# An attention and feed-forward kernel on one core: the opening written in another order, and the third tile of the probabilities transposed ahead of the first value product

## The edit

The opening is spread over steps -1, 0 and 1 in another order, one operation of it is merged, and in every step with `prev` two calls on PE change places.

- ACT: in place of splitting x 1 to 7 in a row, it splits x 1; then x 2 in step -1 behind the squares of the queries; then x 3 to 7 at the end of step -1.
- DVE: two operations on the angles become one. The low part of x 1 and the key's rope table stand behind the rope of the queries of step -1. `opening` is replaced by `late_x` and `masks`: x 2 and three masks ahead of the scaling of the key in step -1, five masks at the end of step -1, x 3 to 5 at the end of step 0, x 6 and 7 in step 1 as before.
- POOL: the gather of batch 1 moves from ahead of step -1 to behind `rms` of step -1.
- Raw x of batch 1 has a place of its own, `x_second`, where `oT` lies later. PE waits for each batch's `x_lo` by itself.
- PE: `turn_probs(n0, 2, cur)` stands ahead of `values(n0, 0)`.

```diff
+        x_second = at("x_second", 185.75, [P, KC, P])
-        x_raw = [q1[:, :, :], q2[:, :, :]] + ...
+        x_raw = [q1[:, :, :], x_second[:, :, :]] + ...
@@ gpsimd, step
                     pool.tensor_tensor(rms[:, d, :], msq[:, d, :], neg_half[:, :], ALU.pow).then_inc(z.rms_ready, 1)
+                if n.k < 0:
+                    gather(Step(None, 1))
...
             gather(Step(None, 0))
-            gather(Step(None, 1))
             run(pool, step)
@@ scalar
-            for b in range(1, NB):
-                x_hi(b)
+            x_hi(1)
@@ scalar, step: behind the squares of qs
+                    if n.k < 0:
+                        x_hi(2)
@@ scalar, step: behind the copy of the cached keys
+                if n.k < 0:
+                    for b in range(3, NB):
+                        x_hi(b)
@@ vector
-            def opening(n):
-                for b in ((), (2, 3, 4, 5), (6, 7))[n.k + 1]:
+            def late_x(batches):
+                for b in batches:
                     dve.wait_ge(z.x_hi, b + 1)
                     split_x(b)
-                if n.k < 1:
-                    for c in (range(0, 2), range(2, NB))[n.k + 1]:
-                        last = dve.tensor_scalar(mask[:, c, :], key_no, len_f[:, c:c + 1], MASKED, ALU.is_ge, ALU.mult)
-                    link(last)
+            def masks(batches):
+                for c in batches:
+                    last = dve.tensor_scalar(mask[:, c, :], key_no, len_f[:, c:c + 1], MASKED, ALU.is_ge, ALU.mult)
+                link(last)
...
-            link(dve.tensor_scalar(turn, ang, float(1 / (2 * np.pi)), None, ALU.mult))
-            link(dve.tensor_scalar(turn, turn, ROUND, None, ALU.add))
+            link(dve.tensor_scalar(turn, ang, float(1 / (2 * np.pi)), ROUND, ALU.mult, ALU.add))
...
-            dve.wait_ge(z.x_hi, 2)
-            split_x(1)
             dve.wait_ge(z.wkv_hi, 2)
             dve.tensor_tensor(wkv[:, 1, :, :], wkv_raw[:, :, :], wkv[:, 0, :, :].bitcast(F32), ALU.subtract).then_inc(z.wkv_lo, 2)
-            rope_table(kA, kB, kw)
@@ vector, step: behind top(n, 0)
-                if n.it is None and n.k == 1:
-                    opening(n)
+                if n.k == 1:
+                    late_x((6, 7))
@@ vector, step: behind the rope of the queries
+                if n.k < 0:
+                    dve.wait_ge(z.x_hi, 2)
+                    split_x(1)
+                    rope_table(kA, kB, kw)
@@ vector, step: behind the rope of the key, ahead of its scaling by rms
+                if n.k < 0:
+                    late_x((2,))
+                    masks(range(0, 3))
@@ vector, step: at its end
-                if n.it is None and n.k <= 0:
-                    opening(n)
+                if n.k < 0:
+                    masks(range(3, NB))
+                if n.k == 0:
+                    late_x((3, 4, 5))
@@ tensor, step
-                    if n.it is None and n.k + 1 <= 3:
-                        pe.wait_ge(z.x_lo, n.k + 2 if n.k + 1 < 3 else NB)
+                    if n.k + 1 < NB:
+                        pe.wait_ge(z.x_lo, n.k + 2)
...
                 if prev:
+                    turn_probs(n0, 2, cur)
                     values(n0, 0)
-                    turn_probs(n0, 2, cur)
                     values(n0, 1)
```

More of the change, by code:

```diff
@@ L424, in program @@
         key_no = prob[:, 1, 1, 0:KEYS // 2].bitcast(FP16)
-        x_raw = [q1[:, :, :], q2[:, :, :]] + [prob[:, 1, r, 0:HID].rearrange("p (k n) -> p k n", k=KC) for r in (2, 3)]             + [wo_raw[:, r, :].rearrange("p (k n) -> p k n", k=KC) for r in range(REP)]
+        x_raw = [q1[:, :, :], x_second[:, :, :]] + [prob[:, 1, r, 0:HID].rearrange("p (k n) -> p k n", k=KC) for r in (2, 3)]             + [wo_raw[:, r, :].rearrange("p (k n) -> p k n", k=KC) for r in range(REP)]
         ysb, zsb = stage[:, 0, :], stage[:, 1, :]
```

## The program it belongs to

```python
q = rmsnorm(x @ Wq.T) ; k = rmsnorm(x @ Wk.T) ; v = x @ Wv.T     # 32, 8 and 8 heads of 128
q, k = rope(q, pos), rope(k, pos)                                # pos = cache_seqlens + token
kc, vc = k_cache[block_table], v_cache[block_table]              # 512 cached keys a batch
scores = q @ concat(kc, k).T * SCALE ; scores[cached key >= cache_seqlens] = -1e30
x = x + quantised_ffn(softmax(scores) @ concat(vc, v) @ Wo)      # then three more layers
```

## Baseline

| | us |
|---|---|
| median of 3 runs (lowest, highest) | 1437.95 (1437.33, 1438.58) |
| the profiled execution | 1439.96 |
| its span from first to last instruction | 1438.2 |
| PE busy | 1385.8 |
| DVE busy | 1155.2 |
| ACT busy | 943.8 |
| POOL busy | 643.7 |
| mean granted TensorE clock, as a share | 0.986 |

### One profiled run, no edit

The page is one execution under the profiler, slowest core; times in us unless marked ns, Lnnn a source line. Parts: engine busy times, 40 slices in busy tenths (PEclk is TensorE's granted clock), DMA queues, the critical chain, the costliest instruction groups (busy, mean ns, idle before and its releaser), DMA issues.

```text
span 1438.2 us, 24191 instructions
## 1 busy us (share of the span) xinstructions
PE 1385.8 (96%) x8130; PEld 1193.7 (83%) x8130; DVE 1155.2 (80%) x2776; ACT 943.8 (66%) x2344; POOL 643.7 (45%) x725
## 2 busy tenths in 40 slices
PE   4899999999999999999999999999999898999998
PEld 4788888888888888888888888888888665788876
DVE  6888888888888788888888888888989758788853
ACT  5777777877787777777877788777767434232221
POOL 5544553545464546453644465436542123224201
PEclk9999999999999999999999999999999999999998
DMA  4310211121121112111201121101101352011100
GB/s 147 127 48 30 74 60 31 32 72 60 33 71 39 61 35 74 30 60 30 74 31 59 31 78 41 59 31 60 30 30 52 124 201 88 31 59 45 45 8 23
DMA packets 25500, 83.09 MB, mean 58 GB/s; under 512 B 7184, under 2 KB 8080, under 8 KB 21152
## 3 DMA queue, kind: packets, MB, share of 16 engines
q0 software_dynamic: 13600, 42.48, 9.3%
q1 hardware_dynamic: 11152, 38.90, 7.8%
q10 hardware_dynamic: 624, 0.15, 0.0%
HBM read 79.41 MB, written 2.10 MB: 57 GB/s over the span
## 4 chain that ended last, share of the span: by engine, by line
PE 80%; DVE 11%; ACT 3%; issue 3%; POOL 3%; DMA 0%; DVEq 0%; SPq 0%; POOLq 0%; ACTq 0%
PE M L1625 16%; PE O L1680 13%; PE S L1645 13%; PE M L1887 12%; PE T L1667 8%; PE S L1625 7%; PE T L1975 2%; POOL kv_raw L553 2%; PE T L1964 1%; DVE pT L1091 1%; DVE prob L1101 1%; PE T L1625 1%; PE S L1632 1%; ACT pT L706 1%; PE O L1625 1%
## 5 line engine op out<-in xcount | busy, mean ns | idle before, releaser
L553 POOL DMA_INDIRECT kv_raw<-in_kv,rows x256 | 268.7, 1050 | 125.9 <-issue 63.6
L1101 DVE CUSTOM_DVE_ANT_0 prob<-S,mask,rms 128x640 f32<-128x640 f32 x256 | 225.7, 882 | 109.7 <-PE S L1645 107.9
L1645 PE MATMUL S<-kT,qT 128*128 128x320 f32 x1536 | 273.8, 314 | 1.4 <-DVE qT L1446 1.3
L1645 PEld LDWEIGHTS S<-kT,qT 128*128 128x128 f32 x1536 | 241.9, 189 | 19.7 <-DVE qT L1446 1.9
L620 POOL TENSOR_TENSOR vc<-kv_raw,vc 128x512 fp32r<-128x512 f32 x64 | 82.9, 1296 | 381.8 <-ACT vc L878 381.8
L1680 PE MATMUL O<-pT,vc 128*128 128x512 f32 x768 | 242.3, 424 | 8.3 <-DVE pT L1091 7.9
L706 ACT ACTIVATE pT<-T 128x512 fp32r<-128x512 f32 x320 | 187.3, 585 | 93.9 <-PE T L1667 93.8
L1091 DVE TENSOR_TENSOR pT<-T,pT 128x512 fp32r<-128x512 f32 x320 | 219.8, 687 | 24.6 <-ACT pT L706 23.8
L1887 PE MATMUL M<-wq,xT 128*128 128x512 f32 x768 | 206.7, 416 | 17.7 <-DVE wq L1032 12.7
L731 ACT ACTIVATE prob<-prob,nbias 128x640 f32<-128x640 f32 x256 | 211.6, 826 | 16.6 <-DVE nbias L1101 9.3
L1667 PE MATMUL T<-ident,prob 128*128 128x128 f32 x1280 | 192.8, 274 | 2.8 <-DVE prob L1115 2.8
(11 more groups left out here) (294 smaller groups left out, 2341.8 us busy)
## 6 DMA issues: line engine op xcount, KB each, us to landing
wq_raw<-in_wq SPq DMA_DIRECT2D x8, 1024.0 KB, 4.8
wo_raw<-in_wo SPq DMA_DIRECT2D x8, 1024.0 KB, 4.9
wkv_raw<-in_wkv SPq DMA_DIRECT2D x8, 512.0 KB, 3.3
kv_raw<-in_kv,rows POOLq DMA_INDIRECT x256, 3.0
w_raw<-in_w SPq DMA_DIRECT2D x2, 1024.0 KB, 6.8
res<-in_x SPq DMA_DIRECT2D x8, 256.0 KB, 3.5
we_raw<-in_we SPq DMA_DIRECT2D x2, 1024.0 KB, 5.9
out_x<-osb SPq DMA_DIRECT2D x8, 256.0 KB, 3.0
```

The lines of the kernel that those rows point to most:

```text
L553: pool.indirect_dma_start(kv_raw[:, n.par, t, :], None, io["kv"], bass.IndirectOffsetOnAxis(ap=rows[:, n.c, t:t + 1], axis=0))\
L1101: dve.tensor_tensor_reduce(prob[:, n.par, h, :].rearrange("p (a k) -> p a k", a=2), S[:, h % 2, :, 0:HALF], mask[:, n.c, :].rearrange("p ( ...
L1645: ins = pe.matmul(S[:, h % 2, half, 0:HALF], qT[:, a, h * P:(h + 1) * P], kT[:, b, half * HALF:(half + 1) * HALF], start=(a == 0 and b == ...
```

## Measured

The edit hardly moved the run time (-0.20%).

The changed kernel takes 1436.24 us in the median of 18 runs (1432.65 to 1437.96); the kernel before took 1438.30 beside it (18 runs, 1437.33 to 1440.68). The ratio is 0.9980, 95% interval 0.9974 to 0.9987: a gain, at the edge of the 0.2% that a measurement of this kernel can tell. Forecast were 1433.8 and a gain of 4.2.

The account below looks back on a forecast made before the run. PE's work was taken to bound steps 2 to 62, with gaps mainly in the opening. Terms of 2.9 and 1.3 us there plus 0 for the exchange, 4.2 in all, took the median from 1437.95 to 1433.8; range 1431.8 to 1437.0.

Parts of the forecast that it names:

- the second rival: Opening's gain does not reach the end, since step 1 lacks something that has not moved: 1437.4 us, chance 0.08.
- Term B: Opening, up to the scaling of the key in step 0 on DVE: starts 1.3 us earlier, POOL arriving last.
- fifth case: Key and value product at full clock, Term B 2.1 us: 1433.0 us, counted within the forecast's 0.56.
- The first rival: POOL's four moved gathers slowed by DVE to 1.55 us each, leaving a gain of 2.2: 1435.7 us, chance 0.22.
- Term A: From step 0's key scaling to step 1's first `top`: 2.9 us shorter, mostly DVE splits and masks moved away.
- The third rival: Exchange on PE shortens waits for `pT` tiles, half of 6.9 us, 3.4 more gained: 1430.4 us, chance 0.07.
- The fourth rival: Exchange on PE releases tile 2's copy on ACT later, 0.1 us a step: 1440.0 us, chance 0.07.

Follow-up runs that it names:

- the filled kernel: Changed kernel plus 25 matmuls on PE that nothing reads, in the opening's idle time: 1434.85 us, ratio 0.9972 to the kernel before.
- the exchange alone: Kernel before with only tile 2's transposes put ahead of value product 0, opening untouched: 1437.69 us, ratio 0.9991.
- the opening alone: Changed kernel with value product 0 again ahead of tile 2's transposes, as in the kernel before: 1437.07 us, ratio 0.9990.
- the filled kernel before: Kernel before plus 36 matmuls on PE that nothing reads, in the opening's idle time: 1442.02 us, ratio 1.0022.
- the second exchange: Changed kernel with tile 3's transposes also put ahead of the second value product: 1441.68 us, ratio 1.0016 to the kernel before.

## Afterwards

### Why the prediction was right or wrong

**The mechanism of the opening.** `qs` near 17.2, the product near 18.3, `rms` near 24, L1498 near 38.5 and the `top` near 44.7 were forecast; 17.01, 18.70, 23.43, 38.06 and 45.05 came, and the projection no longer waits for `xT`. With the gathers or the masks put back, time comes back at the place that the prediction names. The gain also reaches the steps behind, against the second rival: over three profiles of before and four of the changed kernel the first `top` of step 1 comes 3.0 us sooner in the mean, that of step 2 still 2.8.

**Term B: the size right, a step wrong.** The prediction kept 2.93 us for the key and value product. It took 1.67, which was its fifth case. The first `rms` so ended 0.5 sooner than forecast (23.43 against 23.9), the one of step 0 0.8 sooner (37.72 against 38.5), and L1507 did not wait for it as forecast. Of these 0.8, 0.3 is a slip in the prediction's sum: 23.9 + 5.4 is 29.3 and not 29.6. In the first profile B is 1.81; over the three profiles of before (39.68 in the mean) and the four of the changed kernel (38.30) it is 1.4, against 1.3 forecast, because in two of the four the half speed came back at the scores of step 0, and 0.16 of it is an earlier landing of the first input. That the size came out is luck: a product faster than forecast, and scores that gave part of it back.

The first rival, gathers slowed by DVE, did not happen: the four moved ones took 1.03, 1.20, 0.98 and 0.96 beside splits and masks.

**Term A: the step that failed.** Forecast 2.9 us. By the table it is 9.00 - 6.99 = 2.0 in the two first profiles, and 9.22 - 7.60 = 1.6 in the mean over three and four. Two prices were missing.

The first is on DVE. The sum took every DVE row at its duration of before. But with the projection's first half earlier, PE, ACT and POOL come to `vc` earlier, and POOL's 1.34 us now lie over L1117, which ends 0.36 behind `vc`: 1.38 instead of 0.55, 0.83 more ahead of `qT`, and 1.37 in the three other profiles of the changed kernel. The timeline of the kernel before has the two in the other order:

```profile
45.98 0.55 DVE L1115 TENSOR_SCALAR prob<-prob,rsum 128x640 f32<-128x640 f32 x1
...
46.26 1.41 POOL L620 TENSOR_TENSOR vc<-kv_raw,vc 128x512 fp32r<-128x512 f32 x1 [6.51 <-ACT vc L878]
```

That L1117 is on the path shows in the wait of 0.82 for `qT`, and in the filled kernel, where all of PE's work was done earlier and the wait grew to 2.08. The masks show the same price twice more (2.88 instead of 1.86, with `vc` for 1.33 and 1.39). The trace of the kernel before already held it, in rows that the prediction did not read: at 281.77 us L1115 took 0.80, with a subtraction of `wq` on POOL from 281.48 to 282.21, and at 62.05 it took 1.06 behind two of `wo`. At 281.77 too it ended 0.36 behind POOL's operation. The Trainium skill (SBUF — State Buffer, SBUF: two separate sides) has a rule for this: GpSimd shares a pair of ports with a VectorE operation that is in a two-port mode or has two SBUF inputs, by an exclusive lock, so that whichever starts first has the pair for its whole instruction and the other is blocked. These rows agree, 1.38 and 0.80 against 0.55; that L1117 runs in such a mode, no row shows. Another row differs from the rule: at 38.99 in the kernel before L1115 took 0.55 with POOL's `rms`, on 128x5 elements, from 38.55 to 39.75, so not every operation of POOL costs this price. The prediction weighed DVE against POOL for the gathers alone, and not for two plain operations that the change brings together.

The second is the clock. The prediction took half speed of the projection as a property of that instruction: 2.93, because the row says so. It is one of the execution. In the opening PE falls idle at several places, and stretches at 1.2 GHz begin behind them, by the trace's record of the clock at 22.9 and 39.9 us in the first profile and at 28.1 and 41.7 in the fourth; what falls into them runs slowly. Filling the idle time moved the stretch and did not remove it. In three of the four profiles of the changed kernel it covers step 1's scores, for 0.81 each: 0.6 in the mean. The Trainium skill (TensorE: Matmul & The Clock Gate, Part 1: The HAM clock gate) says that the count of slow matmuls at a start changes from run to run of one kernel. The four profiles agree, with these scores at 1.14 in one and at 1.97 in three.

Taken off the forecast, 2.9 - 0.83 - 0.6 is 1.5, close to the 1.6 measured. A and B together gave 3.0 us at the first `top` (48.90 against 45.90 in the mean) where 4.2 were forecast.

**The exchange: 0 forecast, a little more found.** From first `top` of step 2 to first `top` of step 58, four profiles without it took 966.84 to 967.26, and five of the changed kernel or the exchange alone 965.40 to 965.84: 1.4 us between the means. A plain step, from its first projection matmul to the next step's, takes 17.133 before and 17.097 after, each the mean of 40 steps. The prediction said that a difference over 0.03 would show it wrong, and 0.036 is that; the whole came out just past its bounds of 1.2 us. The third rival's cause, fewer waits for `pT`, is not the reason: 7.6 us in 11 waits, 6.9 in 10 before. The exchanged pieces themselves (key and value product, two value products, transposes) changed by 0.002 us. The rest is spread over scores and output products that nobody moved, some thousandths each. Why, these runs do not show. In the profiles the exchange brings more: step 58 takes 21.03 to 21.06 us in the three of before and in that of the opening alone, with a stretch at 1.2 GHz (it begins at 1047.6 in the first profile of before), and 19.72 to 19.74 in all eight that have the exchange once. It is no strict rule, as the filled kernel before has 19.72 and the second exchange 21.00, and the median of the exchange alone, 1.5 us, does not show these 1.3. The fourth rival's mechanism, copies that come too late, exists, but only with a second exchange, and in the steps that reload weights and not in plain ones.

**The conversion to the median.** The prediction took 4.2 off a median of three runs, 1437.95; over 123 runs it is 1438.94. With 3.0 for the opening and 1.4 for the exchange 1434.5 would follow, and 1435.82 is measured. That rest of 1.3 us is not placed. Executions of one kernel differ by the clock: at a mean granted clock of 0.992 the changed kernel took 1432.76 (median of 3), at 0.990 1434.64 (4), at 0.987 1436.87 (11); the kernel before 1437.75, 1438.12 and 1440.09. The profiled executions are no fair draw from them: of the changed kernel they were the third lowest of 18, the second of 8, the lowest of 5 and of 6, and of the kernel before among the highest of theirs. So 6.9 us between two profiles is partly where their half-speed stretches lie, that of step 58 among them, and the 3.0 for the opening, which comes from such profiles, may be more than a typical execution gains there.

The range held the time, in part by luck: the opening fell short by 1.2 us, and the exchange, forecast at 0, gave 1.4. Faster by over 0.2%, the likeliest class, was met only at its edge: 0.14% between the two first medians, 0.20% by the ratio (0.13 to 0.26), 0.22% between the medians over all runs.

### What to carry to other kernels

When work is moved earlier on one engine, look at what it brings side by side on the two others: a price from a row holds only with the neighbours that it had there. Treat a half-speed matmul as a cost of the execution that will fall on something else, and take it into the range, not off the sum. And compare several profiles of each kernel before a difference between two of them is believed: here the same two kernels differed by 6.9 us in one pair of profiles and by 3.1 in the medians.

### What was not expected of the hardware

Matmuls added to keep PE busy in the opening made the kernel before 2.9 us slower in the median. An input's landing moved a whole opening by 0.7 us. And a DVE operation of 0.55 us became one of 1.38 because a POOL operation of 1.34 had started 0.32 us ahead of it.
